# The second layer's cross attention in one stage, with the probabilities applied to the context and Wv and Wo multiplied into one matrix

## What was changed

One function, `one_head_layer`, takes the place of the zeroing stage, the bias stage, the projection stage and the attention stage of this layer. The queries times Wq and Wk, the product Wv Wo and the bias row are made at its head and stay in SBUF. The probabilities multiply the context in its own layout (`ctxn`, a new input with the context's positions on the partitions, loaded whole, 3.3 MB, by transfers issued in the layernorm stage), and that result is multiplied by Wv Wo. The bias row is added to x by GpSimd in 8 instructions beside the attention. `sc` and `pr` have 3 slots where they had 4. The removed functions are left out of the diff below.

```diff
-            layernorm_stage(core, "ln1a", core.x, core.xn, core.xnT, loads=[
-                (wv[:, :], inp["a1_wv"]), (wot[:, 0, :], inp["a1_wot"]), (cols[:, :], inp["a1_cols"]),
-                (bo[:, :], inp["a1_bo"].partition_broadcast(P))])
-            zero_mask_stage(core, "a1_zeroed", zeros[:, :])
-            bias_stage(core, "a1_bias", core.x, cols[:, 1:2], wot[:, 0, :], bo[:, :])
-            wide_head_layer(core, "a1", core.x, 1, D, [inp["a1_wq"]], [inp["a1_wk"].unsqueeze(1)],
-                            cols[:, 0:1], wv, wot, lambda qt, at, n: zeros[:, 0:n])
+            layernorm_stage(core, "ln1a", core.x, core.xn, core.xnT, loads=[
+                (w[:, :, :], inp["a1_w"]), (cols[:, :], inp["a1_cols"]), (bo[:, :], inp["a1_bo"].partition_broadcast(P))],
+                ahead=[(ctxn[:, b, :, :], inp["ctxn"][:, b, :, :], ctxn_in[b]) for b in range(B)])
+            one_head_layer(core, "a1", core.x, w, cols[:, :], bo[:, :], ctxn, ctxn_in)
...
+def one_head_layer(core, name, acc, w, cols, bo, ctxn, ctxn_in):
...
+    TILES, TURN, PV, OUT, ADD = 2 * B, 3, 4, 5, 6
+    chunks = [(c, min(512, SC - c)) for c in range(0, SC, 512)]
+    groups = [(g, min(4, KT - g)) for g in range(0, KT, 4)]
...
+        def _(pe):
+            for b in range(B):
+                pe.matmul(q_bank[b][:, 0:S], wqt, core.xnT[:, b * S:(b + 1) * S], start=True, stop=True).then_inc(q_made, 1)
+            for b in range(B):
+                pe.wait_ge(q_out, b + 1)
+                pe.matmul(qk_bank[b][:, 0:S], wk, qb[:, b * S:(b + 1) * S], start=True, stop=True).then_inc(qk_made, 1)
+            pe.matmul(wvo_bank[:, 0:D], wv, wot, start=True, stop=True).then_inc(wvo_made, 1)
+            pe.wait_ge(bv_spread, 1)
+            pe.matmul(row_bank[:, 0:D], bvb[:, :], wot, start=True, stop=True).then_inc(row_made, 1)
+
+            def score_chunk(t, c):
+                pe.wait_ge(qk_out, max(t // 2, c if t == 0 else 0) + 1)
+                if t > 0:
+                    pe.wait_ge(drained, n * (t - 1) + c + 1)
+                at, wide = chunks[c]
+                pe.matmul(s_bank[c][:, 0:wide], qk[:, t * P:(t + 1) * P], core.ctxT[:, t // 2, at:at + wide],
+                          start=True, stop=True).then_inc(scored, 1)
...
+            def value_group(t, g):
+                pe.wait_ge(turned_out[g % 2], 2 * t + g // 2 + 1)
+                if g == 0 and t % 2 == 0:
+                    pe.wait_ge(ctxn_in[t // 2], 16)
+                if g == 0 and t > 0:
+                    pe.wait_ge(u_out, t)
+                kt, m = groups[g]
+                for i in range(kt, kt + m):
+                    ins = pe.matmul(u_bank[:, 0:P], ctxn[:, t // 2, i, :], prT[:, t % 2, i, :],
+                                    start=(i == 0), stop=(i == KT - 1))
...
+            def output(t):
+                pe.wait_ge(u_out, t + 1)
+                if t > 0:
+                    pe.wait_ge(added, t)
+                pe.matmul(o_bank[:, 0:D], u_sb[:, t % 2, :], wvo[:, :], start=True, stop=True).then_inc(wo_done, 1)
+
+            for s in range(TILES + ADD):
+                for g in range(n):
+                    if 0 <= s - TURN < TILES:
+                        turn_group(s - TURN, g)
+                    if s < TILES:
+                        score_chunk(s, g)
+                    if 0 <= s - PV < TILES and g > 0:
+                        value_group(s - PV, g - 1)
+                        if g == n - 1:
+                            value_group(s - PV, g)
+                    if g == 1 and 0 <= s - OUT < TILES:
+                        output(s - OUT)
...
+        def _(pool):
+            pool.wait_ge(row_out, 1)
+            for t in range(TT):
+                pool.tensor_tensor(acc[:, t, :], acc[:, t, :], row[:, :], ALU.add).then_inc(biased, 1)
+            pool.wait_ge(biased, TT)
...
+        def _(dve):
+            dve.tensor_scalar(bvb[:, :], core.ones[:, :], cols[:, 1:2], None, ALU.mult).then_inc(bv_spread, 1)
+            for b in range(B):
+                dve.wait_ge(q_made, b + 1)
+                dve.tensor_scalar(qb[:, b * S:(b + 1) * S], q_bank[b][:, 0:S], cols[:, 0:1], float(D) ** -0.5,
+                                  ALU.add, ALU.mult).then_inc(q_out, 1)
+            dve.memset(zeros[:, :], 0.0)
+            dve.memset(pr[:, :, SC:], 0.0).then_inc(cleared, 1)
+            dve.wait_ge(row_made, 1)
+            dve.tensor_tensor(row[:, :], row_bank[:, 0:D], bo, ALU.add).then_inc(row_out, 1)
+            dve.wait_ge(cleared, 1)
```

More of the change, by code:

```diff
@@ L380, in _ @@
                 pipelined(dve, nb, 2, 0, step)
[L383 to L543, removed]
-        @block.vector
-        def _(dve):
-            if kts * P > nk:
-                dve.memset(pr[:, :, nk:], 0.0)
-            dve.memset(u_bank[:, 0:P], 0.0).then_inc(setup, 1)
-            dve.memset(nmx[:, :], 0.0).then_inc(acc_done, 2)
-            def maxima(v, k, cs):
-                t = UN * v + k
-                for c in cs:
-                    at, w = chunks[c]
-                    dve.wait_ge(scores_ready, nch * t + c + 1)
-                    if c == 0 and not first(v, k, 0, 4):
-                        dve.wait_ge(exp_done, t - 3)
-                    dve.sem_inc(passed, 1)
-                    dve.tensor_tensor_reduce(sc[:, k % 4, at:at + w], s_bank[c][:, 0:w], mask(k % 2, at, w), 1.0,
-                                             LOWEST, ALU.add, ALU.max, mx[:, k % 2, c:c + 1]).then_inc(scores_read, 1)
-            def step(v, k):
-                if live(v, k, ACC):
-                    t = UN * v + k - ACC
-                    b, _ = place(RING * v + (k - ACC) // 2)
-                    dve.wait_ge(wo_done, t + 1)
-                    dve.wait_ge(acc_done, t + 1)
-                    dve.wait_ge(recip_done, t + 1)
-                    tile = acc[:, 2 * b + k % 2, :]
-                    slot = (k - ACC) % 4
-                    dve.scalar_tensor_tensor(tile, o_bank[:, 0:D], rtot[:, slot:slot + 1], tile, ALU.mult,
-                                             ALU.add).then_inc(acc_done, 1)
-                if live(v, k, OUT):
-                    t = UN * v + k - OUT
-                    dve.wait_ge(pv_done, t + 1)
-                    dve.tensor_copy(u_sb[:, (k - OUT) % 2, :], u_bank[:, 0:P]).then_inc(u_out, 1)
-                if live(v, k, 0):
-                    maxima(v, k, range(0, 1))
-                if live(v, k, TURN):
-                    copy_group(dve, dve.tensor_copy, v, k, 1)
-                if live(v, k, 0):
-                    maxima(v, k, range(1, nch))
-                    dve.wait_ge(scores_read, nch * (UN * v + k + 1))
-                    dve.tensor_reduce(nmx[:, k % 4:k % 4 + 1], mx[:, k % 2, :], X, ALU.max, negate=True).then_inc(max_ready, 1)
-                if live(v, k, RECIP):
-                    slot = (k - RECIP) % 4
-                    dve.wait_ge(exp_done, UN * v + k - RECIP + 1)
-                    dve.reciprocal(rtot[:, slot:slot + 1], tot[:, slot:slot + 1]).then_inc(recip_done, 1)
-            pipelined(dve, tiles, UN, ACC, step)
@@ L594, in bias_stage @@
-def bias_stage(core, name, acc, bv, wo_t, bo):
-    nc = core.nc
-    spread, mixed, added = core.sem(name + "_spread"), core.sem(name + "_mixed"), core.sem(name + "_added")
-    with ExitStack() as ctx:
-        bvb = core.sb(ctx, name + "_bvb", [P, P], F32)
-        row = core.sb(ctx, name + "_row", [P, D], F32)
-        block = ctx.enter_context(nc.Block())
-        @block.tensor
-        def _(pe):
-            pe.wait_ge(spread, 1)
-            pe.matmul(core.bank[0][:, 0:D], bvb[:, :], wo_t, start=True, stop=True).then_inc(mixed, 1)
-        @block.vector
-        def _(dve):
-            dve.tensor_scalar(bvb[:, :], core.ones[:, :], bv, None, ALU.mult).then_inc(spread, 1)
-            dve.wait_ge(mixed, 1)
-            dve.tensor_tensor(row[:, :], core.bank[0][:, 0:D], bo, ALU.add).then_inc(added, 1)
-            dve.wait_ge(added, 1)
-            dve.tensor_tensor(acc[:, :, :], acc[:, :, :], row[:, :].unsqueeze(1).broadcast_to([P, TT, D]),
-                              ALU.add).then_inc(added, 1)
-            dve.wait_ge(added, 2)
@@ L2397, in _ @@
             dve.wait_ge(added, B)
-def wide_head_layer(core, name, acc, heads, dh, wq_blocks, wk_blocks, bq, wv, worep, zeros):
+def one_head_layer(core, name, acc, w, cols, bo, ctxn, ctxn_in):
     nc = core.nc
-    blocks = heads * dh // P
-    per = heads // blocks
-    qk = nc.dram_tensor(name + "_qk", (blocks, P, per, B * S), F32, kind="Internal").ap()
-    v_rows = nc.dram_tensor(name + "_v_rows", (B, P, heads, KT * dh), F32, kind="Internal").ap()
-    wide_project_stage(core, name + "_proj", heads, dh, wq_blocks, wk_blocks, bq, float(dh) ** -0.5, wv, qk, v_rows)
-    with ExitStack() as ctx:
-        qs = core.sb(ctx, name + "_qs", [P, 4, S], F32)
-        vs = core.sb(ctx, name + "_vs", [P, 4, KT, dh], F32)
-        def load(sp, b, h, k, sem):
-            m, j = (h // per, h % per) if per > 1 else (h, 0)
```

(159 more changed lines are left out.)

125 lines of the change are left out of this document (removed).

## The program it belongs to

```python
def _L1_xattn_ref(k, v, q, Wk, Wv, bv, Wq, bq, Wo, bo):
    kp = jnp.einsum('bsd,ed->bse', k, Wk)
    vp = jnp.einsum('bsd,ed->bse', v, Wv) + bv
    qp = jnp.einsum('bsd,ed->bse', q, Wq) + bq
    scale = 1.0 / jnp.sqrt(jnp.float32(kp.shape[-1]))
    scores = jnp.einsum('bqd,bkd->bqk', qp, kp) * scale
    probs = jax.nn.softmax(scores, axis=-1)
    ctx = jnp.einsum('bqk,bkd->bqd', probs, vp)
    return jnp.einsum('bqd,ed->bqe', ctx, Wo) + bo
...
x = x + _L1_xattn_ref(ctx_1024, ctx_1024, _layernorm(x, axis=-1), ...)
```

## Where the time went without the edit

| | us |
|---|---|
| time, median of 3 runs | 2265.96 (2264.5 to 2266.3) |
| the profiled execution's own time | 2262.66 |
| its span in the profile | 2260.9 |
| mean granted TensorE clock over the span | 0.92 |
| TensorE matmul busy | 1960.8 (87%) |
| VectorE busy | 1327.2 (59%) |
| ScalarE busy | 1287.4 (57%) |
| GpSimd busy | 130.0 (6%) |

### Its profile

One profiled execution on the slowest core, in us unless ns is written; L12 is line 12 of the kernel. 1 busy time (PEld: TensorE's weight loads), 2 busy tenths in 40 slices (PEclk: granted clock), 3 DMA queues, 4 the chain that ended last, 5 costly groups with the idle time before them and its releaser, 6 DMA issues. The chain is left out here.

```text
span 2260.9 us, 43949 instructions
## 1 busy us (share of the span) xinstructions
PE 1960.8 (87%) x17262; PEld 1377.0 (61%) x17262; DVE 1327.2 (59%) x3288; ACT 1287.4 (57%) x2059; POOL 130.0 (6%) x349
## 2 busy tenths in 40 slices
PE   5799999945856766999999999999993589999997
PEld 4577777723543463777777777777772346666663
DVE  5788888865454524554555545555446566666662
ACT  3799999931325612555555555555562346666662
POOL 3000000000012211000000000000000300000000
PEclk9899999976977877999999999999996789999997
DMA  7311112103235141000000000000000822112110
GB/s 273 99 56 56 55 53 57 39 15 97 110 72 131 47 128 47 1 2 1 1 1 1 1 1 1 1 1 1 1 1 15 261 83 61 51 54 58 53 34 14
DMA packets 64796, 115.16 MB, mean 51 GB/s; under 512 B 11497, under 2 KB 37821, under 8 KB 64593
## 3 DMA queue, kind: packets, MB, share of 16 engines
q1 hardware_dynamic: 62257, 103.64, 15.3%
q0 software_dynamic: 2336, 8.72, 1.1%
HBM read 79.02 MB, written 33.29 MB: 50 GB/s over the span
## 5 line engine op out<-in xcount | busy, mean ns | idle before, releaser
L2616 ACT ACTIVATE a_prT<-bank 128x512 f32<-128x512 f32 (+1 forms) x448 | 232.7, 565 | 327.9 <-PE bank L2525 327.7
L1587 DVE CUSTOM_DVE_ANT_0 a_attn_junk<-wide,a_mask 128x801 f32<-128x801 f32 (+1 forms) x256 | 247.6, 992 | 124.3 <-PE wide L1418 124.2
L1530 ACT ACTIVATE a_attn_prT<-bank 128x512 f32<-128x512 f32 (+1 forms) x448 | 237.2, 566 | 122.0 <-PE bank L1435 109.6
L2641 DVE CUSTOM_DVE_ANT_0 a_sc<-wide,a_zeros 128x1024 f32<-128x1024 f32 (+1 forms) x256 | 243.1, 987 | 91.8 <-PE wide L2511 91.8
L1876 DVE CUSTOM_DVE_ANT_0 a_attn_sc<-wide,a_mask 128x801 f32<-128x801 f32 (+1 forms) x256 | 252.9, 989 | 14.9 <-PE wide L1730 13.2
L1746 PE MATMUL bank<-ident,a_attn_sc 128*128 128x128 f32 x1664 | 244.9, 276 | 15.2 <-ACT a_attn_prT L1835 14.1
L1746 PEld LDWEIGHTS bank<-ident,a_attn_sc 128*128 128x128 f32 x1664 | 198.6, 141 | 62.6 <-issue 42.5
L2525 PE MATMUL bank<-ident,a_sc 128*128 128x128 f32 x1664 | 231.3, 277 | 1.5 <-ACT a_prT L2616 1.5
L2525 PEld LDWEIGHTS bank<-ident,a_sc 128*128 128x128 f32 x1664 | 185.4, 141 | 54.4 <-issue 28.1
L1841 ACT ACTIVATE a_attn_sc<-a_attn_sc,a_attn_nmx 128x1601 f32<-128x1601 f32 x128 | 209.6, 1638 | 5.7 <-DVE a_attn_nmx L1882 5.6
L2511 PE MATMUL wide<-a_kT,a_qT 64*128 64x512 f32 (+1 forms) x1024 | 211.0, 529 | 0.0
(11 more groups left out here) (460 smaller groups left out, 2611.4 us busy)
## 6 DMA issues: line engine op xcount, KB each, us to landing
a_ks<-a_k_parts SPq DMA_DIRECT2D x384, 75.0 KB
a_k_parts<-a_proj_kp SPq DMA_DIRECT2D x24, 416.0 KB, 5.3
a_v_rows<-a_proj_vb SPq DMA_DIRECT2D x8, 936.0 KB, 6.5
a_vs<-a_v_rows SPq DMA_DIRECT2D x32, 234.0 KB
a_q_stack<-a_proj_qp SPq DMA_DIRECT2D x18, 256.0 KB, 3.5
a_qx<-a_q_stack SPq DMA_DIRECT2D x128, 36.0 KB
moe_w1b<-in_e_w SPq DMA_DIRECT2D x15, 256.0 KB, 3.1
ctxT<-in_ctxT SPq DMA_DIRECT2D x4, 832.0 KB, 10.5
```

The source lines that it names most:

```text
L1530: act.activation(prT[0:keys, u % PRT, kt:kt + m, :], bank_of(s, f"W{g}")[0:keys, 0:m * S].rearrange("p (t q) -> p t q", q=S), ACT.Exp).the ...
L1587: dve.tensor_tensor_reduce(junk[:, n % 2, 0:w], S_WIDE[n % 2][:, 0:w], mask(qt, at, w), 1.0, LOWEST, ALU.add, ALU.max, mx[:, p % 2, qt, e, ...
L2616: copy = lambda out, src: act.activation(out, src, ACT.Copy)
L2641: dve.tensor_tensor_reduce(sc[:, s % 2, h, at:at + w], S_WIDE[h][:, 0:w], zeros[:, 0:w], 1.0, LOWEST, ALU.add, ALU.max, mx[:, s % 2, h, p: ...
```

## A guess before measuring

It took the layer's stages as serial up to the first score and TensorE as the attention's limit: 2265.96 us less 38.9 ahead of the scores and 1.5 for the clock gives 2225.6 us, range 2220.5 to 2231.

## On the chip

| | before | after |
|---|---|---|
| median us (4 runs each) | 2265.23 (2264.42 to 2266.3) | 2222.70 (2221.38 to 2228.19) |
| the profiled execution's own time | 2262.66 | 2221.38 |
| its span in the profile | 2260.9 | 2219.6 |
| the layer's last layernorm copy ends, to first score | 46.62 | 7.14 |
| first score to the stage's last matmul, start to start | 61.75 | 59.71 |

What follows compares the result with a forecast made beforehand.

Steps and rivals of the forecast that it cites:

- What bounds the layer: Steady part of the attention: TensorE is the limit, busy for all of 591.3 to 617.4 us, with the same work after.
- The sum ahead of the scores: Last layernorm copy to first score, 46.6 us before: first score then starts near 542.1 us, 38.9 us saved.
- the new head of the stage: Before the first score: 0.6 us to enter, 6.4 us query products, 0.7 us Wv Wo and bias row.
- the context's load: Ahead of the first value product: 3.3 MB take about 10 us from near 530 us, in time; may disturb by a microsecond.
- The clock: First scores, at granted clock 0.81 after 7.4 us of idleness: at full clock 1.5 us less, 62.2 to about 60.7 us.
- The possible disturbances: In the attention stage: the context's load and GpSimd's bias adds may both disturb by a microsecond.
- GpSimd's adds: Bias adds on 8 tiles beside the attention: about 7 us, wanted only after six steps; may disturb by a microsecond.
- strongest rival: All eight steps: adds and load delay VectorE's drains and TensorE's waits over 5 us a step, near 2272 us; slower 0.02.
- the two mis-sized terms: Ahead of and in the first scores: the stage's new head, with 6.4 us of query products, and the clock's 1.5 us.

## Looking back

### Why the prediction was right

**The main cause.** Everything that stood between the layernorm and the first score was serial, and most of it is gone. That stretch took 46.6 us before and 7.1 us after, 39.5 us of the 42.5 us gained (2265.23 to 2222.70 us, ratio 0.9814, interval 0.9802 to 0.9826). The value projection and its transfers are the larger part: with it alone taken from the kernel before, the stretch fell by 27.1 us and the kernel took 2236.6 us; with it alone put back into the changed kernel, within SBUF, the stretch grew by 22.0 us and the kernel took 2245.9 us. The rest of the gain ahead of the scores, 12.4 us for the separate stages, the loads of Wq and Wk and the queries' trip through DRAM, is known by difference: no run took these away one by one.

**What bounds the layer.** The prediction said that TensorE limits the attention and that the change gives it the same work there. The steady part was TensorE at 100% of the stretch before and after, and a step took 7.35 us and 7.34 us. Multiplying the probabilities with the context saved nothing by itself in the attention; what it saved was the preparation of the values.

**The sum ahead of the scores.** The prediction added up the time between the layernorm's last copy and the first score and took 38.9 us off it; it was 39.5 us. It put the new head of the stage at 7.7 us (0.6 to enter, 6.4 for the query products, 0.7 for Wv Wo and the bias row); the trace has 0.73, 5.96 and 0.45 us. The query products came out shorter, since the granted clock rose before they were done: it was 0.50 up to 540 us, 0.69 from 540 to 541 us and 1.00 behind that, where in the kernel before it stayed at 0.50 for the first 5 us of the same products. The two small products behind them ran at the full clock. Of the 0.73 us of entry, about 0.4 us are a delay by the context's load, told below.

The 46.6 us by parts, from the profiles of the kernel before, the changed kernel, and the two with the value projection alone taken out or put back:

| part | us | from |
|---|---|---|
| 52 value products and copies | 22.0 | put back alone into the changed kernel |
| their context loads, their stores and what these delayed | 5.0 | 27.07 (taken alone from the kernel before) less 22.03 |
| zeroing and bias stages, wait for Wq and Wk | 6.2 | last layernorm copy to first query product: 6.97 without the projection, 0.73 after |
| first query product to first score: slower products, trip through DRAM, stage border | 6.2 | 12.58 without the projection, 6.41 after |
| left in the changed kernel | 7.1 | the changed kernel |

**The clock.** The prediction gave 1.5 us to TensorE's clock and argued from the 0.81 granted in the first scores, which followed 7.4 us of idleness. This was the right mechanism with the term sized too small: from first score to last matmul it became 2.04 us shorter (61.75 to 59.71 us). In the kernel before, the clock was at 0.50 for the first 4 us of scores, which alone is worth 2.0 us. That it is the clock is shown by two kernels that differ only in what TensorE does ahead of the first score: idle for 10.1 us, the first scores run at a granted clock of 0.71 and the stretch takes 62.70 us; busy for 7.9 of 10.3 us, the clock stays at 1.00 and it takes 59.81 us. The Trainium skill says in "TensorE: Matmul & The Clock Gate", Part 1, that the engine's clock has a level for idleness at 1.2 GHz and one for activity at 2.4 GHz, and that activity is what lifts it. The traces agree: the granted clock was 0.50 where TensorE had been idle just before the first scores (577 to 581 us in the kernel before), 0.62 over the whole idle stretch of 10.1 us, in which it fell, and 1.00 in the steady part.

**The possible disturbances.** The prediction allowed a microsecond each for the context's load and GpSimd's adds, and had as its strongest rival that the two would slow VectorE and TensorE through all steps. Neither slowed the attention. The load had landed 13.9 us ahead of its first use, although it took about 14 us from its first issue (529.2 us) where some 10 us were expected. The drains of scores on VectorE took 0.69 us beside GpSimd's adds and 0.69 us without them. The load's one cost lies elsewhere: the bias row's load, issued just ahead of it, took 6.5 us instead of 3.1 us and held up the layernorm stage's end, for about 0.4 us (an entry of 0.73 us, against 0.32 us in the kernel that had the value projection put back and no such load). The Trainium skill says in "SBUF — State Buffer", section "SBUF: two separate sides", that VectorE and GpSimd share one pair of ports, and that of a VectorE instruction with two inputs in SBUF and a GpSimd instruction that reads SBUF the one that starts second waits until the other is done. A drain reads its scores from PSUM and only the zeros from SBUF, so by that rule it doesn't wait; the trace agrees, with 0.69 us for the 512 column drains between 543.3 and 546.0 us, beside the adds, as for the later ones. The adds' length was sized wrong, at about 7 us from another GpSimd instruction on tiles of the same size; they took 3.35 us.

**The predicted time.** 2225.6 us was forecast and 2222.7 us measured, 2.9 us lower; by the medians the kernel gained 1.9% where 1.8% was forecast. Of the 2.9 us, 0.7 us are that the kernel before has a median of 2265.23 us over 4 runs, where the forecast started from 2265.96 us over 3. In the layer, 0.6 us are the shorter head and 0.5 us the clock, and 0.5 us of that were lost again between the last matmul and the next layernorm (1.93 us before, 2.44 us after), a place at which the prediction expected no change; by chance this loss hid about one of the two mis-sized terms. The remainder, about 1.5 us, lies outside the layer, where stages with the same code moved by up to 1.9 us each between the two profiled executions; no run here says why. A changed kernel's run at 2228.19 us, beside three near 2222 us, shows that spread too.

### What to carry to other kernels

Where a projection stands behind a softmax product and the products can be reordered, so that the weights are multiplied with each other once (128 x 128 here), the long operand's projection vanishes from the head of the stage, and the inner loop costs the same if the head's width equals the context's. In a kernel made of stages like this one, look for the gain ahead of the loop: sum the time from the last input to the first instruction of the loop, and test with one part taken out whether that time is serial, as it was here. A stage that begins right behind other matmuls also starts at the full clock, which was worth 2 us here; an idle stretch of 7 to 10 us ahead of dense matmuls cost 2 to 3 us beyond its own length. A large load issued early can hold up a small one that a stage's end waits for (6.5 us instead of 3.1 us here, and a stage begun 0.4 us later).

### What the runs showed of the hardware

- GpSimd added two 128 x 128 float32 tiles in 0.457 us (median of 8), while its subtract and multiply with two values per partition on a tile of the same size took 0.85 us (median, in each of the layernorms), although it reads only one tile. The instruction with one tile as input was the slower one by 1.86 times.
- An idle gap of 2.4 us on TensorE left the granted clock at 1.00 and the first 24 score instructions at 8.61 us; after a gap of 6.8 us they took 10.76 us, after one of 7.4 us 10.54 us, after one of 10.1 us 11.49 us. So the loss did not simply grow with the gap.
- The four 0.85 MB loads of the context, issued one behind the other, moved 336 GB/s in the stretch from 535 to 542 us, in which TensorE ran the query products and VectorE and ScalarE their copies. A 64 KB load issued just ahead of them took 6.5 us to land, against 3.1 us in the kernel before and 3.1 us in the kernel without these four.
